# Graph layers on one core: the last chunk of each layer scanned in two parts, and the carry table loaded elsewhere

## The edit

- In a layer's last chunk the 32 picks fill the last 32 columns. The first 48 columns are added after picks 22 and 24 and scanned after picks 25, 26, 28 and 30. After the last pick the remaining 8 columns are added and scanned, starting from column 48's result; all 32 features go in one scan for each step.
- The two parts lie one behind the other in the scan's buffers, and are laid out apart: 48 columns, then 8.
- The mixes of that chunk go after picks 14, 16, 18 and 20 (before: 17, 19, 21, 23).
- The second lay of the chunk before (`lay(i - 1, 1)`) stands behind the four evictions of the last chunk (before: ahead of the first).
- The table TF is loaded on ScalarE's queue, as soon as the correction has landed, into room of the second one-hot buffer (before: on the sync queue, after the last store has landed, into the second store buffer).
- The one-hots of the next layer's first block are compared and cast after the last scans and the carries.

```diff
+CUT3 = 48
+AT3 = 32 * (CUT3 + 1)
+MIX_CUT = (14, 16, 18, 20)
+ADDS_CUT = (22, 24)
+SCANS_CUT = (25, 26, 28, 30)
...
-    n = main3(i % NCH)
-    return C - n + k if k < n else C - KPE + k - n
+    return C - picks3(i) + k
...
+            Fx3 = OH[1][:, :, :].rearrange("p a b -> p (a b)")[:, 0:64 * NC].bitcast(F32).rearrange("p (c f) -> p c f", f=64)
...
-                e.wait_ge(f_["back"], 16 * (2 + l))
-                e.dma_start(O3[1][:, 0:NC, :], TF[0:NP, :].rearrange("(p c) f -> p c f", p=128)).then_inc(s_fx, 16)
...
-                    if k in MIX:
-                        mix(MIX.index(k))
+                    mixes = MIX_CUT if d == NCH - 1 else MIX
+                    if k in mixes:
+                        mix(mixes.index(k))
...
+            def lay_cut(l, step):
+                i = (l + 1) * NCH - 1
+                e.wait_ge(*z3.at("early", 4 * l + 2 * step + 2))
+                if step == 0:
+                    e.wait_ge(*z3.at(f"o{i % 2}", 16 * (i // 2)))
+                e.copy(O3[i % 2][:, 0:CUT3, 32 * step:32 * step + 32],
+                       OFA[step][:, :, 1:CUT3 + 1].rearrange("p f j -> p j f")).then_inc(z3["lay_a"], 1)
+
+            def lay_rest(l, step):
+                i = (l + 1) * NCH - 1
+                e.wait_ge(*z3.at("scan", 4 * i + 2 * step + 2))
+                e.copy(O3[i % 2][:, CUT3:C, 32 * step:32 * step + 32],
+                       OFB[step][:, :, 1:].rearrange("p f j -> p j f")).then_inc(z3["lay"], 1)
...
-                        masks(i, 0)
+                        (masks_cut if c == NCH - 1 else masks)(i, 0)
                     widen(n0, 0)
                     widen(n0, 1)
-                    if c:
+                    if c and c < NCH - 1:
                         lay(i - 1, 1)
                     for d in range(4):
                         e.wait_ge(*z3.at("mm", 4 * i + d + 1))
@@ -2679,18 +2715,29 @@
                         if i and d == 0:
                             e.wait_ge(*z3.at("scan", 4 * i))
                         w = 16 if d < 3 else 8
-                        e.copy(V3[:, :, 16 * d + 1:16 * d + w + 1].rearrange("p f j -> p j f"),
+                        to = V3[:, :, 16 * d + 1:16 * d + w + 1]
+                        if c == NCH - 1:
+                            to = V3A[:, :, 16 * d + 1:16 * d + w + 1] if d < 3 else V3B[:, :, 1:w + 1]
+                        e.copy(to.rearrange("p f j -> p j f"),
                                ps[3][:, 0:32 * w].rearrange("p (a b) -> p a b", b=32)).then_inc(z3["eev"], 1)
                         if c and d == 0:
-                            masks(i, 1)
+                            (masks_cut if c == NCH - 1 else masks)(i, 1)
                         if d < 2:
                             widen(n0, d + 2)
                 i = (l + 1) * NCH - 1
-                for m in (3, 4):
-                    for g in range(PG):
-                        widen(blocks3(i) + m, g)
+                lay(i - 1, 1)
+                for g in range(PG):
+                    widen(blocks3(i) + 3, g)
...
-                    lay(i, step)
+                    lay_cut(l, step)
+                for step in range(2):
+                    lay_rest(l, step)
+                for g in range(2):
+                    widen(blocks3(i + 1), g)
...
+            def add_cut(i, d):
+                if d == 0:
+                    e.wait_ge(*z3.at(f"g{i % 3}", 16 * gathered3(i)))
+                else:
+                    e.wait_ge(*z3.at("red", picked3(i) + CUT3 - C + picks3(i)))
+                e.wait_ge(*z3.at("eev", 4 * i + 4))
+                n = CUT3 // 2
+                v = V3A[:, :, n * d + 1:n * d + n + 1].rearrange("p f j -> p j f")
+                x_ = e.tensor_tensor(v, v, G3[i % 3][:, n * d:n * d + n, :], ALU.add)
+                if d == 0:
+                    vc.up(x_.then_inc(vec, 1))
+                else:
+                    x_.then_inc(z3["add"], 1)
+
+            def scan_cut(i, step, half):
+                l = i // NCH
+                op0, op1 = ((ALU.mult, ALU.add), (ALU.add, ALU.max))[step]
+                if half == 0:
+                    if step:
+                        e.wait_ge(*z3.at("early", 4 * l + 2))
+                    e.wait_ge(*z3.at("scan", 4 * i))
+                    for t_ in (MRA, MRB):
+                        vc.up(e.memset(t_[step][:, :, 0], -BIG if step else 0.0).then_inc(vec, 1))
+                    vc.up(e.tensor_copy(V3A[:, :, 0], OF[step][:, :, C]).then_inc(vec, 1))
+                    e.wait_ge(vec, vc.n)
+                    e.wait_ge(*z3.at("add", 2 * i + 1))
+                    e.wait_ge(*z3.at("mr", 2 * i + step + 2))
+                    e.wait_ge(*z3.at("lay", 2 * i + step - 1))
+                x0, x1 = (CUT3 + 1) * 16 * half, (CUT3 + 1) * (16 * half + 16)
+                e.tensor_tensor_scan(OFf[step][:, x0:x1], MRf[step][:, x0:x1], psv[:, x0:x1], 0.0, op0,
+                                     op1).then_inc(z3["early"], 1)
+
+            def finish(i):
+                l = i // NCH
+                e.wait_ge(*z3.at("red", picked3(i + 1)))
+                v = V3B[:, :, 1:].rearrange("p f j -> p j f")
+                e.tensor_tensor(v, v, G3[i % 3][:, CUT3:C, :], ALU.add).then_inc(z3["add"], 1)
+                e.wait_ge(*z3.at("early", 4 * l + 4))
+                for step in range(2):
+                    op0, op1 = ((ALU.mult, ALU.add), (ALU.add, ALU.max))[step]
+                    if step:
+                        e.wait_ge(*z3.at("scan", 4 * i + 2))
+                    a_ = vc.up(e.tensor_copy(V3B[:, :, 0], OFA[step][:, :, CUT3]).then_inc(vec, 1))
+                    e.wait_ge(vec, a_)
+                    e.wait_ge(*z3.at("add", 2 * i + 2))
+                    x0, x1 = AT3, 32 * (C + 2)
+                    e.tensor_tensor_scan(OFf[step][:, x0:x1], MRf[step][:, x0:x1], psv[:, x0:x1], 0.0, op0,
+                                         op1).then_inc(z3["scan"], 2)
+
+            def borders(i):
...
+                        if b < NB3 + NBX - 1:
+                            one_hots(blocks3(i) + b + 1, SPREAD[b].get(r, ()))
+                        if c == NCH - 1 and k in ADDS_CUT:
+                            add_cut(i, ADDS_CUT.index(k))
+                        if c == NCH - 1 and k in SCANS_CUT:
+                            scan_cut(i, *divmod(SCANS_CUT.index(k), 2))
                         if c and k in ADDS3:
                             add(i - 1, ADDS3.index(k))
                         if c and k in SCANS3:
                             scan(i - 1, *divmod(SCANS3.index(k), 2))
                 i = (l + 1) * NCH - 1
-                for d in range(2):
-                    add(i, d)
-                for step in range(2):
-                    scan(i, step, 0)
-                    scan(i, step, 1)
+                finish(i)
                 carries_v(e, vc, l)
-                e.wait_ge(*z3.at("scan", 4 * i + 4))
+                one_hots(blocks3(i + 1), range(PG))
+                borders(i)
+                e.wait_ge(*z3.at("lay_a", 2 * l + 2))
```

More of the change, by code:

```diff
@@ L440, in program @@
             V3 = psv[:, 0:32 * (C + 1)].rearrange("p (f j) -> p f j", j=C + 1)
-            OF = [sb(ph, f"l3of{i}", [128, 32, C + 1]) for i in range(2)]
-            MR = [sb(ph, f"l3mr{i}", [128, 32, C + 1], BF16) for i in range(2)]
+            OFf = [sb(ph, f"l3of{i}", [128, 32 * (C + 2)])[:, :] for i in range(2)]
+            MRf = [sb(ph, f"l3mr{i}", [128, 32 * (C + 2)], BF16)[:, :] for i in range(2)]
+            OF, MR = ([t_[:, 0:32 * (C + 1)].rearrange("p (f j) -> p f j", j=C + 1) for t_ in b_] for b_ in (OFf, MRf))
+            OFA, MRA = ([t_[:, 0:AT3].rearrange("p (f j) -> p f j", j=CUT3 + 1) for t_ in b_] for b_ in (OFf, MRf))
+            OFB, MRB = ([t_[:, AT3:32 * (C + 2)].rearrange("p (f j) -> p f j", j=C - CUT3 + 1) for t_ in b_]
+                        for b_ in (OFf, MRf))
+            V3A = psv[:, 0:AT3].rearrange("p (f j) -> p f j", j=CUT3 + 1)
+            V3B = psv[:, AT3:32 * (C + 2)].rearrange("p (f j) -> p f j", j=C - CUT3 + 1)
             O3 = [sb(ph, f"l3o{i}", [128, C, 64]) for i in range(2)]
@@ L445, in program @@
                 "p (a b) -> p a b", b=128) for i in range(2)]
-            XB = OF[0][:, :, :].rearrange("p a b -> p (a b)")[:, 0:32 * GR].rearrange("p (a b) -> p a b", b=32)
-            XT = [OF[0][:, :, :].rearrange("p a b -> p (a b)")[:, 1024 + 256 * i:1280 + 256 * i].rearrange(
+            XB = OFf[0][:, 0:32 * GR].rearrange("p (a b) -> p a b", b=32)
+            XT = [OFf[0][:, 1024 + 256 * i:1280 + 256 * i].rearrange(
                 "p (a b) -> p a b", b=128) for i in range(2)]
@@ L451, in program @@
             AP = hpb[:, :].bitcast(F32)[:, 640:768]
-            QN = OF[1][:, :, :].rearrange("p a b -> p (a b)")[:, 0:NC * 32].rearrange("p (a b) -> p a b", b=32)
+            QN = OFf[1][:, 0:NC * 32].rearrange("p (a b) -> p a b", b=32)
             QS = sb(ph, "qs", [128, 2, HB * 32], F32R)
@@ L505, in program @@
```

(52 more changed lines are left out.)

## The program it belongs to

```python
for l in range(5):
    h = concat([x[dst], x[src], edge_attr @ eW + eb]) @ pW + pb      # per edge, 32 features
    ssum = segment_sum(h, dst)
    mean = ssum / maximum(cnt, 1)
    mx   = segment_max(h, dst)
    x    = relu((concat([x, mean, ssum, mx]) @ poW + pob) @ lW + lb)
x = layernorm(x0 + x)
```

## The kernel as it stood

| | us |
|---|---|
| median of 3 runs | 11225.13 |
| the profiled execution | 11225.51 |
| its span in the profile | 11223.7 |
| TensorE matmuls busy | 10398.1 (93%) |
| VectorE busy | 8224.1 (73%) |
| ScalarE busy | 6746.0 (60%) |
| GpSimd busy | 7957.2 (71%) |
| picks of layer 3 (L2566) | 5387.6 in 28280 matmuls |
| five picks of a last chunk in a row | 7.69 |
| lay (L2641) x280 | 994.3, mean 3.551 |
| scan of half the rows (L2805) x560 | 1146.3, mean 2.049 |

### One profiled run, no edit

How to read it: one execution, slowest core, us unless ns; L and a number is a source line. 1 busy time by engine, 2 the same in 40 slices (tenths; PEclk the granted TensorE clock), 3 DMA queues, 4 the chain that set the end, 5 groups by cost and what they waited for, 6 DMA issues and landing times. The chain is left out here.

```text
span 11223.7 us, 153682 instructions
## 1 busy us (share of the span) xinstructions
PE 10398.1 (93%) x55429; PEld 10117.4 (90%) x55429; DVE 8224.1 (73%) x12109; ACT 6746.0 (60%) x6670; POOL 7957.2 (71%) x8074
## 2 busy tenths in 40 slices
PE   5999589996999999998999899989999899989998
PEld 4999578886999999998999899989999899989997
DVE  4766578886999999986666666766666667766666
ACT  2444345555999999974555456545555465545554
POOL 5777777775666667656777677767777777767776
PEclk9999799997999999999999999999999999999998
DMA  7444234433333333323333333333333333333333
GB/s 241 139 127 125 68 88 101 100 99 125 90 89 87 92 87 90 89 70 94 111 111 108 95 108 109 105 101 105 111 110 104 98 108 107 108 95 111 109 110 94
DMA packets 661714, 1183.70 MB, mean 105 GB/s; under 512 B 189916, under 2 KB 448777, under 8 KB 641849
## 3 DMA queue, kind: packets, MB, share of 16 engines
q1 hardware_dynamic: 361837, 847.67, 22.7%
q0 software_dynamic: 283040, 292.41, 13.1%
q10 hardware_dynamic: 16504, 40.39, 1.1%
HBM read 798.71 MB, written 423.45 MB: 109 GB/s over the span
## 5 line engine op out<-in xcount | busy, mean ns | idle before, releaser
L2566 PE MATMUL ps<-qs,oh 128*128 128x416 f32 (+1 forms) x28280 | 5387.6, 349 | 13.9 <-ACT oh L2653 7.3
L2370 POOL DMA_INDIRECT l3g<-TQ,srcs x4305 | 4182.3, 971 | 1639.9 <-issue 1010.9
L2566 PEld LDWEIGHTS ps<-qs,oh 128*128 128x128 f32 x28280 | 5169.2, 188 | 78.6 <-ACT oh L2653 8.9
L2774 DVE TENSOR_REDUCE l3g<-ps 128x32 f32<-128x416 f32 x3535 | 2021.1, 584 | 1811.3 <-PE ps L2566 1810.8
L2653 ACT CAST oh<-nd 128x1664 fp32r<-128x1664 bf16 (+3 forms) x1160 | 1731.6, 1496 | 1438.2 <-DVE nd L2768 1438.2
L2234 PE MATMUL ps<-l2mm,l2oh 128*128 128x384 f32 (+3 forms) x12544 | 2311.8, 346 | 24.5 <-DVE l2mm L2308 24.5
L2234 PEld LDWEIGHTS ps<-l2mm,l2oh 128*128 128x128 f32 x12544 | 2279.2, 188 | 40.6 <-DVE l2mm L2308 25.3
L2218 POOL DMA_INDIRECT l2g<-Y,place x1568 | 1605.4, 1024 | 738.3 <-issue 395.4
L2308 DVE TENSOR_TENSOR l2mm<-l2hl,psv 128x1664 fp32r<-128x1664 f32 x784 | 1472.9, 1879 | 0.0
L2641 ACT COPY l3o<-l3of 128x1792 f32<-128x1792 f32 x280 | 994.3, 3551 | 648.3 <-DVE l3of L2805 648.3
L2249 ACT ACTIVATE l2oh<-l2far,l2one 128x512 fp32r<-128x512 f16 x1568 | 1135.6, 724 | 218.5 <-PE ps L2234 45.6
(11 more groups left out here) (471 smaller groups left out, 6838.5 us busy)
## 6 DMA issues: line engine op xcount, KB each, us to landing
W<-l3o SPq DMA_DIRECT2D x140, 1792.0 KB
l3g<-TQ,srcs POOLq DMA_INDIRECT x4305
l3t<-AT SPq DMA_DIRECT2D x140, 448.0 KB
mneg<-KG SPq DMA_DIRECT2D x140, 416.0 KB
l3km<-KG SPq DMA_DIRECT2D x140, 390.0 KB
X<-KG SPq DMA_DIRECT2D x140, 384.0 KB
X<-KG SPq DMA_DIRECT2D x140, 360.0 KB
W<-l1o SPq DMA_DIRECT2D x28, 952.0 KB, 4.1
```

What stands on the lines that cost most here:

```text
L2370: e.indirect_dma_start(G3[s][:, j, :], None, TQ, bass.IndirectOffsetOnAxis(ap=srcs[:, c * C + j:c * C + j + 1], axis=0)).then_inc(z3[f"g{s ...
L2566: x_ = e.matmul(ps[n % 3][:, 0:32 * w], OH[b % 2][:, g, 128 * r:128 * r + 128], QS[:, p, 32 * n0:32 * (n0 + w)], start=g == 0 and p == 0, ...
L2774: e.tensor_reduce(G3[i % 3][:, slot3(i, k), :], ps[r % 3][:, 0:32 * PH].rearrange("p (h f) -> p f h", f=32), AXX, ALU.max).then_inc(z3["re ...
```

## On the chip

About level: a run takes 0.35% more time than it did.

The changed kernel takes 11264.49 us (median of 8 runs, 11260.24 to 11272.1) against 11225.83 us before (8 runs, 11222.72 to 11232.33). The ratio is 1.0035, 95% interval 1.0024 to 1.0046: slower by 38.7 us.

The account below looks back on a forecast made before the run. Between layers the last chunk's scans, lays and store, the carry correction and GpSimd's 49 node-row gathers were taken to bound the kernel. Four boundaries gave 30 us, the last layer some 2: +32, so 11257 us, range 11232 to 11272.

Parts of the forecast that it names:

- GpSimd had no room in the middle boundaries: Four middle boundaries: GpSimd's last row comes 5.5 to 8.5 us later, and so does the seventh merge; 4 x 7.5 = 30 us.
- How much later the lay comes: Last chunk: the lay feeding the second-to-last chunk's store, moved behind all four evictions, starts 9 to 12 us later.
- The last layer: Last layer's end: VectorE's layernorm chain is longer than GpSimd's; only the later correction counts, first merge some 2 us later.
- what the two-part scan saves: After the last pick: only 8 of 56 columns left to add, scan and lay; final store some 7 us earlier.
- The opposite outcome: All five boundaries: rows have room, lay comes early, saved 7 us and freed table load show; about 11195 us, chance faster 0.07.

## Afterwards

### Why the prediction was right

**The main cause.** The second lay of the last chunk but one went behind the four evictions of the last chunk. Its store feeds nothing but the node rows, and GpSimd can't begin them before it lands: it idled 23.07 us instead of 11.75, and at the four middle boundaries these 49 rows are what ends last. With this one instruction moved, and nothing else, the kernel before went from 11229.0 to 11275.4 us (ratio 1.0040; the whole change has 1.0035). With it put back between the first two evictions, the changed kernel went from 11264.5 to 11236.2 us (ratio to the kernel before from 1.0035 to 1.0008).

**That GpSimd had no room in the middle boundaries** was read from its last row at 9977.34 us and a merge at 9980.19 us that waited for nothing. Right: in the changed kernel that merge waits 3.5 to 4.2 us for the last rows at all four. 11.3 us more idle time, less the 3.2 us that GpSimd no longer waits ahead of the scatter (0.30 us, the usual space between two issues, instead of 3.48), is 8.1 us. The boundary from a layer's last edge gather to the next layer's first is 8.0 us longer (105.2 against 97.2), forecast was 7.5. That the two agree so closely is in part luck, since two things that the forecast did not have cancel: from the first row to the seventh merge it took 1.3 us less than that sum has it, and behind this merge 1.2 us more. There TensorE, which had idled 2.58 us while the merge waited, made the same matmuls of the next table in 3.30 instead of 1.76 us (fourth layer's end), at a granted clock of 0.50 where it had been 1.00; the traces show this, and no run isolates it.

**How much later the lay comes** was estimated as 9 to 12 us, from its place behind the fourth eviction and three picks of about 1.5 us, by which the mixes come earlier. Counted from the last chunk's first scan the fourth eviction comes 25.4 us in instead of 27.2, and the lay 25.7 us in instead of 14.4: 11.3 us later.

**The last layer.** VectorE's layernorms are the longer chain there and only a later first merge was to count, 2 us. Counted from the last edge gather the scatter came 8.6 us later, and the table's earlier load gave back 4.7, so that the first merge came 3.9 us later; the chunks ahead of it happened to take 1.0 us less, and the layer is 2.8 us longer. In sum it is 35.7 us inside layer 3 and 38.7 by the medians; forecast was 32.

**One term was mis-sized: what the two-part scan saves.** The final store was to come some 7 us earlier. Counted from the last chunk's first scan its issue moved by 4.0 us in the fourth layer (56.5 to 52.5 us) and 2.8 in the fifth (55.2 to 52.4). Behind the last take alone (VectorE's reading of the last pick out of PSUM) the change saves more than 7: in the fifth layer the store was issued 14.6 us after that take started before (11165.86 - 11151.27), and 4.2 us after (11199.83 - 11195.68). But the last take itself comes 7.7 us later, counted from the first scan. TensorE waits 0.61 us at each of three mixes (and as the evictions are tied to the one-hot casts, the picks behind them come later still), and 3.2 us instead of 1.46 before the last three picks, whose one-hots VectorE compares between the scans. These picks themselves took 7.27 instead of 4.64 us, at a mean granted clock of 0.60. So the carries are ready only 1.6 us earlier in the fourth layer and 0.4 in the fifth. The outcome did not turn on it, since the carries were ready 9.6 us before GpSimd came to them.

**The opposite outcome** was that rows land with room to spare and the saving shows at five boundaries, 11195 us. Neither half holds. Even with the lay early the changed kernel stayed above the one before: 11243.7 us with it ahead of all evictions, where TensorE waited 3.86 us at a mix and GpSimd 7.11 us for the carries; 11236.2 us with it behind the first. And the table's load moved alone changed the first four layers by -0.2 us together, the seventh merge waiting 1.67 us for rows instead. In the better place, between the first two evictions, the middle boundaries, from a layer's last edge gather to the next layer's first, are still 2.0 us longer than before (99.2 against 97.2). By the traces about half of it lies ahead of the scatter and half behind the seventh merge. Ahead of the scatter it is 1.1 us on average, 1.5 in three of the four: the last pick is taken 10.8 us later after the first scan there, the carries are ready 1.5 us later, and GpSimd waits 4.04 us for them instead of 3.48, although its rows too started 1.6 us later. Behind the seventh merge, which waits about 2.2 us for rows, it is 1.0 us: at each of the four, one of the next table's first two sets of eight matmuls took 2.3 to 3.3 us instead of 1.76, at the lower clock in whole or in part. No run separates the two.

### What to carry to other kernels

When a change shortens the end of a stage, look first at which engine's queue ends that stage, and for everything that releases its first instruction: here one 3.5 us copy, far from the code that was to be made faster. A store that looks like bookkeeping may be the start signal of the longest serial queue, so its producer belongs ahead of work that nothing waits for yet. Putting scans between the last picks also delays the picks, so their saving must be counted against the later last pick, not only from the last pick on. And where a merge begins to wait, the matmuls behind it may run at the lower clock.

### What the runs showed of the hardware

TensorE's granted clock fell inside the last chunk of the changed kernel. The last three picks, 24 matmuls, of the kernel before (start and end us, us, busy times of the engines, granted clock, DMA share, GB/s):

```profile
11146.50:11151.30 4.80, 4.64 (x24) 4.29 (x24) 1.21 (x3) 0.04 (x1) 3.58 (x5) 1.00 0.16 25
```

The picks ahead of them and the same three picks, in the changed kernel:

```profile
11172.40:11184.50 12.10, 12.10 (x66) 11.68 (x64) 8.41 (x15) 4.86 (x4) 0.35 (x1) 1.00 0.58 217
11187.70:11195.10 7.40, 7.27 (x24) 6.81 (x24) 3.87 (x4) 2.83 (x1) 5.67 (x6) 0.60 0.14 27
```

Before, TensorE had idled 1.46 us and went on at the full 2.4 GHz. In the changed kernel it idled 3.21 us after 12.1 us of work at full clock, and the next three picks took 7.27 instead of 4.64 us at a mean granted clock of 0.60. That mean is a mix of two levels: up to 11193.5 us the granted clock was 0.50 (1.2 GHz), and from 11193.6 us on 1.00. The Trainium skill (TensorE: Matmul & The Clock Gate, Part 1, "What's actually happening") has these two states, 1.2 and 2.4 GHz, and nothing between them, and this trace agrees. In all five last chunks of the changed kernel these picks took more, 6.0 to 7.4 us. In the changed kernel with the lay between the evictions a wait of 3.19 us at the same place of the fifth layer left the clock at 1.00 and the picks at 4.67 us. So a wait of this length cost up to 2.8 us more than itself, but not each time.

The clock fell behind the waiting seventh merge too: at the fourth layer's end it was 0.50 from 10016.8 to 10022.7 us in the changed kernel, after TensorE had idled 2.58 us, and 1.00 from 9980.2 to 9993.3 us before, where that merge did not wait.

Two large DMAs at once: with the carry table's load issued 1.38 us after the last store, the load took about 9.9 us to the first merge, at a DMA share of 0.99 and 375 GB/s; issued after the store had landed it took 6.75 us at 0.74 and 266 GB/s. It is not the queue that makes the difference: in the changed kernel the load is issued on ScalarE's queue too, but 12.8 us behind the store, and took 6.67 us.
